# Row products that read the normalised row from PSUM, and one pair of PSUM banks for the scores

### What does this kernel compute?

```python
# x: (1250, 512); _layernorm has no affine part
x = x + _L0_gnn_ref(_layernorm(x), edge_index, ...)
x = x + _L0_ffn_ref(_layernorm(x)[None], Wq, bq, keys, w_down, w_up)[0]
x = x + _L1_gnn_ref(_layernorm(x), W, b, src, dst)
x = x + _L1_ffn_ref(_layernorm(x)[None], W)[0]

# _L0_ffn_ref: 8 heads, 2 x 64 key columns, 256 keys in each half, best 8
q = (x @ Wq + bq).reshape(-1, 8, 128)
s1 = einsum('bhc,hnc->bhn', q[..., :64], keys[:, 0])
s2 = einsum('bhc,hnc->bhn', q[..., 64:], keys[:, 1])
s1t, i1 = top_k(s1, 8)
s2t, i2 = top_k(s2, 8)
scores, best = top_k(s1t[..., :, None] + s2t[..., None, :], 8)   # of 64
indices = take(i1 * 256 + i2, best)                              # 64 rows for each token
inner = einsum('bd,bhkd->bhk', x, w_down[indices])
vals = relu(inner) * softmax(scores)
out = einsum('bhk,bhkd->bd', vals, w_up[indices])
```

### What was edited?

VectorE still writes y to SBUF, now two tiles deep instead of three. ScalarE copies it into one of two PSUM banks, and the row products read it there. These two banks were the second pair for the scores, so all heads now use one pair, and the scores of a head wait until the search of the head before has read its own. The step numbers move: y is made three steps earlier, and the eight heads take every second step from -7 to 7, where before they lay between -4 and 6. TensorE has a short loop ahead of the first tile for the steps that now fall before it.

```diff
--- before.py
+++ after.py
@@ -62,13 +62,13 @@
 NU = len(UNITS)
 
 
-Y_STATS, Y_NORM = -14, -11
-HEADS = (-4, -3, -1, 0, 2, 3, 5, 6)
+Y_STATS, Y_NORM = -17, -14
+HEADS = (-7, -5, -3, -1, 1, 3, 5, 7)
 BEST, PLACE, CODES, MATCH, ROWS, INDEX, SOFTMAX = 8, 9, 10, 11, 12, 13, 15
-Y_ROOT, Y_FLIP, Y_COPY = -13, -10, -9
-QUERIES = (-9, -7, -5, -3)
-Q_COPY = (-8, -6, -4, -2)
-SCORES = (-6, -5, -3, -2, 0, 1, 3, 4)
+Y_ROOT, Y_FLIP, Y_COPY, Y_KEEP = -16, -13, -12, -2
+QUERIES = (-12, -10, -8, -6)
+Q_COPY = (-11, -9, -7, -5)
+SCORES = (-9, -7, -5, -3, -1, 1, 3, 5)
 EXPS = 12
 LATE = 11
 
@@ -97,7 +97,7 @@
     k.big = sb("big", 16 * 1024)
     k.qk = sb("qk", 4096 + 2048)
     k.outT = sb("outT", FT * NPAD)
-    k.y = sb("y", 3 * D)
+    k.y = sb("y", 2 * D)
     k.yT = sb("yT", D)
     k.qT = sb("qT", H * P)
     k.gt = sb("gt", D)
@@ -237,7 +237,8 @@
     k.ZB = banks[0:2]
     k.RK = banks[4:6]
     k.Q = banks[1]
-    k.S = [banks[2:4], banks[4:6]]
+    k.S = banks[2:4]
+    k.Y = banks[4:6]
     k.O = [k.tr[0][:, :], k.tr[1][:, :]]
 
 
@@ -311,6 +312,7 @@
         k.xvar_ready = sem("xvar_ready")
         k.xsd_ready = sem("xsd_ready")
         k.y_ready = sem("y_ready")
+        k.y_kept = sem("y_kept")
         k.yt_ready = sem("yt_ready")
         k.yT_done = sem("yT_done")
         k.q_ready = sem("q_ready")
@@ -629,6 +631,12 @@
         act.wait_ge(k.yt_ready, i + 1)
         act.activation(k.yT[:, :], k.YT, copy).then_inc(k.yT_done, 1)
 
+    def keep_y(i):
+        act.wait_ge(k.y_ready, i + 1)
+        if i >= 2:
+            act.wait_ge(k.inner_ready, (i - 1) * NG)
+        act.activation(k.Y[i % 2], k.y[:, (i % 2) * D:(i % 2 + 1) * D], copy).then_inc(k.y_kept, 1)
+
     def copy_q(i, c):
         act.wait_ge(k.q_ready, 4 * i + c + 1)
         if c == 0:
@@ -646,6 +654,8 @@
             y_root(i)
         if at == Y_COPY:
             copy_yT(i)
+        if at == Y_KEEP:
+            keep_y(i)
         if at in Q_COPY:
             copy_q(i, Q_COPY.index(at))
         if at == EXPS:
@@ -847,7 +857,7 @@
         dve.wait_ge(k.ysd_ready, i + 1)
         dve.reciprocal(k.tsd[:, 2:3], k.tsd[:, 0:1])
         dve.drain()
-        dve.tensor_scalar(k.y[:, (i % 3) * D:(i % 3 + 1) * D], k.x[:, i * D:(i + 1) * D], k.tmv[:, 0:1],
+        dve.tensor_scalar(k.y[:, (i % 2) * D:(i % 2 + 1) * D], k.x[:, i * D:(i + 1) * D], k.tmv[:, 0:1],
                           k.tsd[:, 2:3], ALU.subtract, ALU.mult).then_inc(k.y_ready, 1)
 
     def x_add(i):
@@ -880,11 +890,11 @@
         dve.wait_ge(k.s_ready, i * H + h + 1)
         dve.sem_inc(k.s_seen, 1)
         for c in range(2):
-            dve.max(k.top[:, c * HK + h * 8:c * HK + h * 8 + 8], k.S[h % 2][c][:, 0:NK])
+            dve.max(k.top[:, c * HK + h * 8:c * HK + h * 8 + 8], k.S[c][:, 0:NK])
         dve.drain()
         for c in range(2):
             dve.max_index(k.topi[:, c * HK + h * 8:c * HK + h * 8 + 8],
-                          k.top[:, c * HK + h * 8:c * HK + h * 8 + 8], k.S[h % 2][c][:, 0:NK])
+                          k.top[:, c * HK + h * 8:c * HK + h * 8 + 8], k.S[c][:, 0:NK])
         dve.drain().then_inc(k.topk_done, 1)
 
     def best():
@@ -985,13 +995,15 @@
                 dve.memset(k.agg1[:, (g - NG + FT) * NPAD:(g - NG + FT + 1) * NPAD], 0.0)
             n = i * NG + g
             r = g % RING
+            if g == 0:
+                dve.wait_ge(k.y_kept, i + 1)
             dve.wait_ge(k.landed[r], (n // RING + 1) * (16 * GS))
             for s in range(GS):
                 j = g * GS + s
                 slot = (r * GS + s) * 2 * D
                 ins = dve.tensor_tensor_reduce(
                     out=k.big[:, slot:slot + D], in0=k.big[:, slot:slot + D],
-                    in1=k.y[:, (i % 3) * D:(i % 3 + 1) * D],
+                    in1=k.Y[i % 2],
                     scale=k.prob[:, (i % 2) * HK + j:(i % 2) * HK + j + 1], scalar=0.0, op0=ALU.mult, op1=ALU.add,
                     accum_out=k.inner[:, j:j + 1])
             ins.then_inc(k.inner_ready, 1)
@@ -1250,7 +1262,7 @@
     def flip_y(i):
         pe.wait_ge(k.y_ready, i + 1)
         for f in range(FT):
-            c = (i % 3) * D + f * P
+            c = (i % 2) * D + f * P
             ins = pe.transpose(k.YT[:, f * P:(f + 1) * P], k.y[:, c:c + P], ident)
         ins.then_inc(k.yt_ready, 1)
 
@@ -1266,10 +1278,10 @@
 
     def scores(i, h):
         pe.wait_ge(k.qT_done, i * H + h + 1)
-        pe.wait_ge(k.topk_done, max(i * H + h - 1, 0))
+        pe.wait_ge(k.topk_done, i * H + h)
         for c in range(2):
             half = slice(64 * c, 64 * c + 64)
-            ins = pe.matmul(k.S[h % 2][c][:, 0:NK], k.qT[half, h * P:(h + 1) * P],
+            ins = pe.matmul(k.S[c][:, 0:NK], k.qT[half, h * P:(h + 1) * P],
                             k.keys[half, h * NK:(h + 1) * NK], start=True, stop=True)
         ins.then_inc(k.s_ready, 1)
 
@@ -1311,6 +1323,8 @@
     for i in range(1, NT):
         flip_gelu(i, i % 2)
     pe.wait_ge(k.x1_done, NT)
+    for at in range(Y_FLIP, -LATE):
+        search_step(1, at)
     for i in range(NT):
         tile(i)
```

### Where does the old version spend its time?

The page is one execution under the profiler, slowest core; times in us unless marked ns, Lnnn a source line. Parts: engine busy times, 40 slices in busy tenths (PEclk is TensorE's granted clock), DMA queues, the critical chain, the costliest instruction groups (busy, mean ns, idle before and its releaser), DMA issues.

```text
span 1511.5 us, 16301 instructions
## 1 busy us (share of the span) xinstructions
PE 1221.3 (81%) x3954; PEld 576.0 (38%) x3955; DVE 988.6 (65%) x2906; ACT 345.6 (23%) x914; POOL 855.7 (57%) x921
## 2 busy tenths in 40 slices
PE   3778779995597888788897898889878897779287
PEld 1333345554343334244352443434434332334133
DVE  4777764024678986958868678598595986555311
ACT  0111120012523232222322323223232232220010
POOL 5777720000567666766766767577576677643212
PEclk9999999996699999999999999999999999999689
DMA  8200000000799999999998999899899999977343
GB/s 349 113 0 0 0 0 0 0 1 1 266 346 359 322 346 356 347 348 336 365 339 329 358 343 363 316 346 372 300 366 349 339 366 386 358 277 255 139 141 123
DMA packets 105756, 378.66 MB, mean 251 GB/s; under 512 B 11824, under 2 KB 11826, under 8 KB 104536
## 3 DMA queue, kind: packets, MB, share of 16 engines
q0 software_dynamic: 94720, 343.40, 61.6%
q1 hardware_dynamic: 10968, 34.48, 6.3%
HBM read 359.53 MB, written 19.41 MB: 251 GB/s over the span
## 4 chain that ended last, share of the span: by engine, by line
PE 40%; DVE 30%; issue 10%; DVEq 6%; another core or an unknown queue 5%; DMA 3%; ACT 3%; POOL 2%; POOLq 0%; SPq 0%; ACTq 0%
PE tr L1302 14%; DVE big L992 13%; PE acc L1204 6%; DVE topi L886 4%; PE acc L1164 4%; PE acc L1280 3%; PE acc L1262 3%; DVE top L883 3%; PE tr L1351 3%; PE tr L1327 2%; PE acc L1234 2%; DVEq L752 2%; POOL big L493 2%; DVEq L884 1%
## 5 line engine op out<-in xcount | busy, mean ns | idle before, releaser
L493 POOL DMA_INDIRECT big<-in_wdu,idx x640 | 668.5, 1045 | 475.5 <-DVE idx L931 182.1
L1302 PE MATMUL tr<-big,diag 128*128 128x512 f32 x1280 | 622.2, 616 | 119.2 <-ACT diag L666 67.7
L992 DVE CUSTOM_DVE_ANT_0 big<-big,y,prob 128x512 f32<-128x512 f32 x640 | 450.0, 746 | 52.9 <-DMA big<-in_wdu,idx 37.0
L1302 PEld LDWEIGHTS tr<-big,diag 128*128 128x128 f32 x1280 | 231.8, 192 | 431.7 <-issue 312.0
L666 ACT ACTIVATE diag<-ident,inner 128x128 f32<-128x128 f32 x640 | 219.4, 393 | 496.6 <-DVE inner L992 313.3
L1164 PE MATMUL acc<-outT 128*128 128x512 f16 (+1 forms) x612 | 126.1, 345 | 32.8 <-POOL outT L482 14.7
L482 POOL TENSOR_SCALAR outT<-gt,big 128x128 f16<-128x128 f16 x153 | 130.2, 864 | 21.8 <-PE acc L1164 11.0
L1280 PE MATMUL acc<-AT,gt 128*128 128x512 f32 (+1 forms) x240 | 108.7, 538 | 24.8 <-DVE outT L877 12.2
L883 DVE MAX8 top<-acc 128x8 f32<-128x256 f32 x160 | 60.9, 422 | 99.3 <-PE acc L1272 48.6
L758 DVE TENSOR_SCALAR outT<-big 128x1250 f16<-128x1250 f16 x204 | 110.0, 594 | 17.8 <-PE acc L1164 12.2
L877 DVE TENSOR_TENSOR outT<-outT,acc 128x512 f32<-128x512 f32 (+1 forms) x120 | 70.0, 585 | 71.7 <-remote 50.5
(11 more groups left out here) (220 smaller groups left out, 755.8 us busy)
## 6 DMA issues: line engine op xcount, KB each, us to landing
sorted_rows<-big SPq DMA_DIRECT2D x8, 1280.0 KB, 18.1
big<-in_wdu,idx POOLq DMA_INDIRECT x640
big<-in_we SPq DMA_DIRECT2D x8, 1024.0 KB, 14.0
x<-sorted_rows SPq DMA_DIRECT2D x14, 512.5 KB, 3.5
x<-in_x SPq DMA_DIRECT2D x1, 2304.0 KB
qk<-in_wq SPq DMA_DIRECT2D x1, 2048.0 KB, 19.8
big<-in_w0t SPq DMA_DIRECT2D x1, 1024.0 KB, 28.2
qk<-in_keys SPq DMA_DIRECT2D x1, 1024.0 KB, 19.5
```

The source lines that it names most:

```text
L493: pool.indirect_dma_start(out=k.big[:, slot * 2 * D:(slot + 1) * 2 * D], out_offset=None, in_=k.wdu_d, in_offset=bass.IndirectOffsetOnAxis ...
L992: ins = dve.tensor_tensor_reduce(out=k.big[:, slot:slot + D], in0=k.big[:, slot:slot + D], in1=k.y[:, (i % 3) * D:(i % 3 + 1) * D], scale= ...
L1302: ins = pe.matmul(k.O[i % 2], k.diag[:, c:c + P], k.big[:, slot:slot + D], start=(g == 0 and s == 0), stop=(g == NG - 1 and s == GS - 1))
```

### How fast was the old version?

| What | Value |
| --- | --- |
| Median of three runs | 1508.9 us (1497.51 to 1518.68) |
| The profiled execution, its own time | 1513.29 us |
| Its span in the trace | 1511.5 us |
| TensorE (PE) busy | 1221.3 us, 81% |
| VectorE (DVE) busy | 988.6 us, 65% |
| GpSimd (POOL) busy | 855.7 us, 57% |
| ScalarE (ACT) busy | 345.6 us, 23% |
| Chain of work that ended last | PE 40%, DVE 30%, issue 10%, DVEq 6% |

### What was expected?

The prediction took the gather transfers to bound the search stage: of at most 60 us it credited 30, with copies in slack and the single pair's cost mostly paid back, giving 1480 us, range 1446 to 1511.

### What happened to the run time?

Run time went up by 3.3%.

The changed kernel takes 1562.73 us (median of ten runs, 1545.6 to 1568.24) against 1510.6 us before (ten runs): a ratio of 1.0331, 95% interval 1.0283 to 1.038. It is slower by 3.3%. The ten fall into four quick ones (1545.6 to 1559.0 us, on average 2.7% above before) and six slow ones (1562.53 to 1568.24), and the profiled execution, 1545.79 us, is like the quickest, so the two traces differ by 32.5 us of span where the medians differ by 52, and the rest of the difference is in no trace.

What follows compares the result with a forecast made beforehand.

Steps and rivals of the forecast that it cites:

- transfers set the pace: Stage that gathers rows and searches: DMA transfers are the limit, at a DMA share of 0.93 between 800 and 1000 us.
- a quicker feed is worth 30 us: Gather issue on GpSimd: faster gathers lift the transfer rate; about half of at most 60 us is gained, 30 us.
- the 60 us that the prediction halved: Search stretch, some 900 us: lifting its 342 GB/s towards the last stretch's 366 gives at most 7%, 60 us.
- the products hold GpSimd off: VectorE's 640 row products with two SBUF inputs delay GpSimd's gathers, 1045 against 940 ns: 67 us of GpSimd time.
- ScalarE's copies fall in slack: ScalarE's ten copies of y to PSUM fit into its slack, so no time was charged for them.
- the wider spread of the heads pays: Search steps: eight heads over 15 steps instead of 11 pay back most of TensorE's waits under one score-bank pair.
- the single pair might cost 40 us: Rival: one score-bank pair ties TensorE to VectorE, half a microsecond at each of 80 heads; about 1520 us, no own chance.

### Why was the prediction wrong?

The main cause of the measured 3.3% is the new step numbers, and next to them the wait ahead of the copy of y. The step numbers put into the kernel before by themselves, with y in SBUF and two pairs of score banks, made it 2.2% slower (1.0218, interval 1.0125 to 1.0311). The single pair of banks on top left it there (1.0219), the reads from PSUM without the wait too (1.018, the intervals overlap), and the wait brought it to 1.0331. The wait is shown both ways: put into the kernel before by itself it cost 1.4% (1.0143), and moving the copy away from the tile's end took the changed kernel to 1.018. For the step numbers the way back holds only with y in SBUF: there, every number one later gave all of the 2.2% back (0.9969), but with the products reading PSUM the same shift gave nothing back (1.018 without it, 1.0206 with it). In its place stands a cost of 1.8% that comes with the products' reads from PSUM and the copy, and whose cause is open. So the costs do not simply add up.

The wait and the numbers work in the same way: TensorE or ScalarE comes late, the ring slots are freed late, and GpSimd stands before a full ring. It waited for TensorE 82.4 us before, 99.3 with the wait alone, 116.2 with the new numbers alone, and 174.4 in the changed kernel.

Point by point:

- **That transfers set the pace, and that a quicker feed is worth 30 us.** This step failed: the gain did not come. The prediction took the DMA share of 0.93 as a sign that the feed was the limit, and half of what a rise from 342 to 366 GB/s, 7%, would give as the gain. (By the shares that stand beside these rates, 0.93 and 0.97, the same rise is 4%.) GpSimd's busy time did fall by 55 us (668.5 to 613.3), and its idle time ahead of the gathers rose by 87 (475.5 to 562.1). The page before shows how little there was to gain: VectorE sat idle ahead of its 640 products for 52.9 us in all, 37.0 of them for transfers, so the 60 us that the prediction halved were not there (an estimate from these numbers). With the new step numbers, the reads from PSUM without the wait (1.018) and y in SBUF with one pair of banks (1.0219) cannot be told apart, where 30 us would be 2%. With the numbers one later the reads from PSUM, with the copy, even cost 1.8% (1.0221 against 1.0041).
- **That the products hold GpSimd off.** Borne out: a gather took 1045 ns before and 958 after, where 940 was forecast; GpSimd's busy time fell by 55 of the 67 us, and the products kept their length (746 and 742 ns). In all runs with y in SBUF the mean is 1034 to 1045 ns, in all with y in PSUM 951 to 958.
- **That ScalarE's copies fall in slack.** This step failed too: a term put at nothing cost about 1.5%. The copy is 0.6 us long, but it waits for the last product of the tile, and the diagonal matrices for TensorE queue behind it. ScalarE sat idle for 38 us ahead of the copies. The prediction priced an instruction and left out its wait.
- **That the wider spread of the heads pays.** Wrong in sign: the new numbers by themselves cost 2.2%, the largest single cost. With y in SBUF it was not the spread but the sharing of steps: queries fell on the steps that already had a unit of the second convolution, and heads on those with its additions. One step later, at the same spread, the cost was gone.
- **That the single pair might cost 40 us**, the way to the slower side that the prediction named. The time did go that way, but not by this mechanism: with the numbers one later and y in SBUF, one pair instead of two took the kernel from 0.9969 to 1.0041 of before, and the longer first search, where each head takes 3.28 us, is 6.6 us between the traces of before and after.

### What carries over to other kernels?

Before crediting a quicker feed, see what the feeder waits for and how long the consumer waits for data: an engine that waits for free slots gained nothing here from being faster, and a DMA share of 0.93 stood beside 37.0 us of waits for transfers in the whole kernel. Price the waits of a new instruction on an in-order engine, not its length: what stands behind it waits too. When work is moved on a grid of steps, look at what already stands on those steps on every engine; with y in SBUF, moving every number by one was worth 2.2%. And do not expect such a repair to carry over: with y in PSUM the same shift was worth nothing.

### What did the runs show that was not expected?

- In the run with the whole change, the numbers one later and the copy at step 10, the record of a score matmul ends at 711.18 us and VectorE proceeds on it only at 717.30. The view names no instruction that ended the wait ("remote"); as the ends of matmuls are modelled in the profile, the record may also end too early. Waits of this kind are in the kernel before too, some of them longer (who waited for whom: total us, times, longest):

```profile
DVE top L883 <- remote: 30.0, 7, 7.8
```

  What holds the signal, and why reading y from PSUM brings the wait to the end of nearly every tile, is not shown by any run here.
- The granted clock falls behind a stall. In the changed kernel, after a stretch in which TensorE had stood idle for 2.59 us, the windows view gives:

```profile
800.00:812.00 12.00, 12.00 (x46) 5.99 (x45) 9.89 (x31) 2.50 (x8) 8.03 (x9) 1.00 0.90 299
...
816.00:822.00 6.00, 6.00 (x14) 2.26 (x13) 1.97 (x7) 0.65 (x3) 1.95 (x3) 0.72 0.78 285
```

  The granted clock is 1.00 ahead of the stall and 0.72 behind it, a mix of the two levels (2.4 and 1.2 GHz). Over the run it fell from 0.951 to 0.928, and a product matmul rose from 616 to 636 ns, 20.5 us of TensorE time (642.7 - 622.2); how much of that lies on the path is not shown.
- The 0.30 us between two gathers takes in a write of 0.12 us at no cost: gathers start 1.25 us apart with it and without it.
